# Last causal attention by quarters of 64 queries, probabilities as stationary operand and values with a column of ones as moving operand

**Profiler page.** The page is one execution under the profiler, slowest core; times in us unless marked ns, Lnnn a source line. Parts: engine busy times, 40 slices in busy tenths (PEclk is TensorE's granted clock), DMA queues, the critical chain, the costliest instruction groups (busy, mean ns, idle before and its releaser), DMA issues.

```text
span 500.3 us, 10813 instructions; the slowest of 8 cores (492.2 to 500.3 us)
## 1 busy us (share of the span) xinstructions
PE 412.5 (82%) x3951; PEld 298.1 (60%) x3951; DVE 335.6 (67%) x825; ACT 270.8 (54%) x574; POOL 281.1 (56%) x559
## 2 busy tenths in 40 slices
PE   0565869999999899799999999897967776699865
PEld 0233535555448687788777868576643355467754
DVE  7886797877327638489998767863652857957130
ACT  2243636665635266298667695675743353385612
POOL 4999983765400124657958868998882644023310
PEclk9977898999999999799999999998997897879995
DMA  7660025000000000000000200040054142000000
GB/s 189 159 172 6 2 59 79 1 0 1 1 0 1 2 0 1 3 0 2 0 1 3 42 1 3 2 90 4 5 109 91 23 96 44 1 4 3 5 4 10
DMA packets 20988, 15.27 MB, mean 31 GB/s; under 512 B 7044, under 2 KB 19660, under 8 KB 20936
## 3 DMA queue, kind: packets, MB, share of 16 engines
q1 hardware_dynamic: 20408, 14.22, 13.7%
q10 hardware_dynamic: 528, 0.36, 0.4%
HBM read 12.32 MB, written 2.10 MB: 29 GB/s over the span
## 4 chain that ended last, share of the span: by engine, by line
PE 45%; POOL 18%; DVE 15%; ACT 9%; issue 6%; DMA 4%; SPq 2%; ACTq 0%; POOLq 0%
PE psum L1753 5%; PE psum L2007 5%; PE psum L1838 4%; PE psum L1636 4%; PE psum L1686 4%; PE psum L1702 4%; DVE arena L1544 3%; POOL rs L848 3%; DMA arena<-scr_key_parts 2%; POOL hv L859 2%; POOL hv L863 2%; PE psum L1662 2%; PE psum L1852 2%; ACT arena L1266 2%; PE psum L1823 2%
## 5 line engine op out<-in xcount | busy, mean ns | idle before, releaser
L848 POOL TENSOR_TENSOR rs<-ve,mhalf 128x2 f32<-128x2 f32 (+1 forms) x58 | 40.7, 701 | 71.6 <-DVE ve L1357 71.6
L1544 DVE TENSOR_REDUCE arena<-psum 128x2 f32<-128x1024 f32 x40 | 46.6, 1217 | 16.9 <-PE psum L1951 12.4
L1001 POOL TENSOR_SCALAR_AFFINE_SELECT arena<-arena 16x32 f32<-16x32 f32 x128 | 21.7, 203 | 53.4 <-ACT arena L1266 53.4
L1266 ACT ACTIVATE arena<-psum 128x1024 f32<-128x1024 f32 (+1 forms) x40 | 33.6, 902 | 31.2 <-PE psum L1984 31.2
L1636 PE MATMUL psum<-WguT,xqT 128*128 128x352 f32 x128 | 46.6, 507 | 2.2 <-ACT xqT L1061 1.5
L859 POOL TENSOR_TENSOR hv<-hv,hm 128x352 f32<-128x352 f32 x32 | 29.5, 943 | 27.7 <-ACT hm L1038 27.6
L2007 PE MATMUL psum<-arena 128*32 128x128 f32 (+7 forms) x768 | 39.6, 254 | 3.8 <-issue 3.3
L2007 PEld LDWEIGHTS psum<-arena 128*32 128x32 f32 x768 | 34.0, 115 | 9.7 <-issue 8.8
L2007 PE MATMUL psum<-arena,ones 128*32 128x128 f32 (+7 forms) x768 | 38.9, 254 | 0.3 <-issue 0.3
L1636 PEld LDWEIGHTS psum<-WguT,xqT 128*128 128x128 f32 x128 | 25.0, 207 | 16.1 <-issue 5.2
L1686 PE MATMUL psum<-arena 128*128 128x512 f32 x64 | 30.5, 618 | 4.9 <-DVE X L1402 4.9
(11 more groups left out here) (186 smaller groups left out, 1082.0 us busy)
## 6 DMA issues: line engine op xcount, KB each, us to landing
scr_key_parts<-arena SPq DMA_DIRECT2D x8, 192.0 KB, 2.8
arena<-scr_key_parts SPq DMA_DIRECT2D x8, 192.0 KB
arena<-in_c_key_rows_dram SPq DMA_DIRECT2D x8, 128.0 KB
arena<-scr_key_parts SPq DMA_DIRECT2D x8, 128.0 KB
arena<-in_L_attn_Wk_dram SPq DMA_DIRECT2D x2, 448.0 KB
arena<-in_L_attn_Wq_dram SPq DMA_DIRECT2D x2, 448.0 KB
arena<-in_L_attn_Wv_dram SPq DMA_DIRECT2D x2, 448.0 KB
X<-in_L_attn_src_dram SPq DMA_DIRECT2D x3, 256.0 KB, 5.6
```

Of the source, the lines that this page charges most:

```text
L848: last = v.tensor_tensor(r, ve[:, u, t:t + tiles], mhalf[:, :].to_broadcast([P, tiles]), ALU.pow)
L1266: v.activation(pr[:, slot(n), :, 0:w], both(("scores", n))[0][:, :, 0:w], ACT.Exp).then_inc(s_p, 1)
L1544: v.tensor_reduce(MXD[:, hf, g, :] if pp == GP else MXP[:, hf, g, pp, :, m], both(("max", hf, g, pp, m))[0], AX_X, ALU.max).then_inc(s_mxd, 1)
```

**Old kernel.**

| | before |
|---|---|
| device time, median of 3 runs | 498.3 us (497.92 to 500.89) |
| span of the profiled execution | 500.3 us on the slowest core (cores 492.2 to 500.3) |
| busy: PE, DVE, POOL, ACT | 412.5, 335.6, 281.1, 270.8 us |
| mean granted TensorE clock, core 0 | 0.930 |
| second scores (L1984): 384 matmuls, PE busy | 14.24 us |
| maxima (L1544): 40 reductions, DVE busy | 46.6 us, 1217 ns each |
| normalising (L1573, L1576), DVE busy | 7.6 and 4.6 us |
| first scores (L1943), on the page | 96 matmuls, 17.2 us |
| subtraction of the weights' last row (`less_row`) | three steps on POOL, within the first 100 us |
| POOL busy in 0 to 50 us, PE busy there | 41.19 us, 22.13 us |

**Reference program.**

```python
x = x + 0.5 * _L0_ffn_ref(_layernorm(x), w_gate, w_up, w_down)        # fp4 gated FFN, width 352
x = x + _L0_attn_ref(_layernorm(x), Wq, bq, Wk, bk, Wv, bv, Wo, ...)  # linear attention (elu + 1), 16 heads of 64, and FFN
x = x + 0.5 * _L0_ffn_ref(_layernorm(x), w_gate, w_up, w_down)
x = x + 0.5 * _L1_ffn_ref(_layernorm(x), w1, b1, w2, b2)              # relu FFN, width 512
x = x + _L1_attn_ref(_layernorm(x), Wk, bk, Wv, bv, Wf, bf)           # causal attention, below
x = x + 0.5 * _L1_ffn_ref(_layernorm(x), w1, b1, w2, b2)

def _L1_attn_ref(x, Wk, bk, Wv, bv, Wf, bf):          # 16 heads; queries and keys of 8, values of 32
    Q = _split_heads(x, H)
    K = _split_heads(x @ Wk + bk, H)
    V = _split_heads(x @ Wv + bv, H)
    scores = jnp.einsum('bhqd,bhkd->bhqk', Q, K) + mask       # causal
    attn = jax.nn.softmax(scores, axis=-1)
    o = jnp.einsum('bhqk,bhkd->bhqd', attn, V)
    o = o.transpose(0, 2, 1, 3).reshape(B, S, -1)
    return x + jax.nn.gelu(o, approximate=False) @ Wf + bf
```

**Change tried.** The last attention goes by quarters of 64 queries instead of halves of 128, so quarter n needs only the key chunks 0 to n. The two pairs of heads of a group share the two halves of a bank's partitions in the first scores. In the values step the probabilities are the stationary operand (64 or 32 columns) and the values the moving one, 33 columns wide: column 33 is ones, which gives the sum of the row; this makes 640 matmuls of what were 768 for values and 768 for sums. The output has queries on the partitions, is normalised by one reciprocal of 2 columns and one multiplication per group, and is turned once per quarter (`o_turn`) before the gelu; the rows of `eWf` and `ebv` are loaded in the matching order. Second scores are 640 matmuls of up to 64 columns (384 of up to 128 before).

Buffers are laid out so that keys, values and probabilities of the last attention no longer share space with what lives until the end of the linear attention's queries; steps that waited for this (`scores` for `q3`, `out_add`, `y_norm`) now wait for `mix_out` alone. For that the norm of x ahead of the linear attention is no longer kept for all tiles but made a second time per group (`n1`), `Eb` is gone (exponentials are written in place), and `Kb` has three buffers. The subtraction of the weights' last row, a GpSimd step with broadcast loads, becomes a matmul with the identity less its last column, copied by ScalarE. The scheduler's tables of priorities are replaced by new ones.

```diff
+QW = OWN * TPC
+QUARTERS = QUERIES // QW
-STRIPS = [[(0, 1, 2, 3, 4, 6), (5, 7)], [(0, 1, 2, 3), (4, 5, 6, 7), (8, 9, 10, 11, 12, 14), (13, 15)]]
-PER_GROUP = [GP * (len(x) - 1) + 1 for x in STRIPS]
+OF_A_PAIR = [[], [range(8)], [range(8)], [range(8), range(8, 16)]]
+OF_A_GROUP = [[range(4)], [], [range(8, 12)], []]
+PER_GROUP = [GP * len(x) + len(y) for x, y in zip(OF_A_PAIR, OF_A_GROUP)]
...
-RINGS = (4, 8)
+SLOTS = 4
...
     for kb in strip:
-        off = OWN * max(kb - TPH * hf, 0)
+        off = OWN * max(kb - TPC * qd, 0) // VD * VD
         found.append((hp, kb, off, at))
-        at += P - off
+        at += QW - off
...
 # scheduler
-add(("less_row", p), ("less_row", p - 1))
+add(("less_row", p), banks=2)
...
+add(("n1", g), ("out_norm", g - 2), ("mix_out",))
+add(("out_add", g), ("mix_out",), ("z3", g), ("n1", g), banks=1)
...
-for m in range((hf + 1) * CHUNKS // HALVES):
-    for pp in range(GP) if m < last_chunk(hf) else (GP,):
-        add(("max", hf, g, pp, m), ("load_keys", m), ("split_own", hf), banks=2)
+for m in range(qd + 1):
+    add(("max", qd, g, m), ("load_keys", m), ("split_own", qd), banks=2)
...
-add(("scores", n), ("turn_max", hf, g), ("q3", GROUPS - 1), ("out_add", GROUPS - 2),
-    *[("y_norm", GROUPS - 1)] * hf, ("values", slot_before(n)), banks=2,
+add(("scores", n), ("turn_max", qd, g), ("mix_out",), ("values", slot_before(n)), banks=2,
...
 # DVE
-for pp in range(GP):
-    n = me.did(v.tensor_copy(MXP[later, hf, g, pp, :, last_chunk(hf)],
-                             MXD[P // 2 * pp:P // 2 * pp + P // 2, hf, g, :]))
...
-me.wait(me.did(v.reciprocal(DN[k % 2], o[:, P:2 * P])))
-for a in range(2):
-    r, other = slice(64 * a, 64 * a + 64), slice(64 - 64 * a, 128 - 64 * a)
-    last = v.tensor_tensor(GT[r, g, P * hf:P * hf + P], o[r, 0:P], DN[k % 2][other, :], ALU.mult)
+o = o[:, 0:GP * (VD + 1)].rearrange("p (a d) -> p a d", d=VD + 1)
+me.wait(me.did(v.reciprocal(DN[:, k % 2, :], o[:, :, VD])))
+v.tensor_tensor(ON[g // 2][:, at:at + GP * VD].rearrange("p (a d) -> p a d", d=VD), o[:, :, 0:VD],
+                DN[:, k % 2, :].unsqueeze(2).to_broadcast([P, GP, VD]), ALU.mult).then_inc(s_on, 1)
...
 # PE, first scores
-n = P // 2 if pp == GP else P
-for a in range(P // n):
+for pp in range(GP):
+    hp, to = GP * g + pp, slice(QW * pp, QW * pp + QW)
     for par in range(2):
         r = slice(HALF_ROWS * par, HALF_ROWS * par + rows)
-        last = mm(o[to, par, :], QS[r, hp, P * hf + at:P * hf + P], KK[m][r, hp, :], start=True,
+        last = mm(o[to, par, :], QS[r, hp, QW * qd:QW * qd + QW], KK[m][r, hp, :], start=True,
...
 # PE, values
 for hp, kb, off, at in pieces:
-    for sums in range(2):
-        for par in range(2):
-            h = 2 * hp + par
-            i = (h + GP * sums) % GH
-            last = mm(bank(b)[VD * i:VD * i + VD, P * sums + off:P * sums + P],
-                      ones1[:, 0:VD] if sums else V[kb // TPC][:, kb % TPC, h, :],
-                      pr[:, slot(n), par, at:at + P - off], start=(kb == 0 and hp % GP == 0),
-                      stop=group_end(n), skip_group_check=True)
+    to = (VD + 1) * (hp % GP)
+    for par in range(2):
+        last = mm(bank(b)[QW * par + off:QW * par + QW, to:to + VD + 1], pr[:, slot(n), par, at:at + QW - off],
+                  V[kb // TPC][:, kb % TPC, 2 * hp + par, :], start=(kb == 0 and hp % GP == 0),
+                  stop=group_end(n), skip_group_check=True)
...
+def o_turn(qd):
+    hf, b = qd // QPH, banks[bank_of["o_turn", qd]]
+    pe.wait_ge(s_on, HGROUPS * (qd + 1))
+    b.free(pe)
+    for k in range(2):
+        last = nc.tensor.transpose(bank(bank_of["o_turn", qd])[:, P * k:P * k + P], ON[k][:, :], ident[:, :])
...
+def less_row(k):                      # PE; ScalarE copies the result to Wk, Wq, Wv
+    for n in range(2):
+        last = mm(bank(b + n), less[:, :], Wraw[k][:, 512 * n:512 * n + 512], start=True, stop=True)
```

More of the change, by code:

```diff
@@ L109 @@
 SOONER = {
[L110 to L114, removed]
@@ L116 @@
+    "row_max": 230, "split": -775, "split_own": -209, "store_parts": 183, "turn_max": -2, "values": -5, "weights": 72,
+    "wf": -103, "x1_turn": 1025, "x_norm": 150, "x_quant": 12, "x_stats": 2, "x_turn": 356, "y_norm": 57, "z": 1290,
+    "z1": -357, "z_turn": 144,
 }
 SINGLE = {
-    ('x_quant', 0): 100, ('down', 3): 17, ('e_v', 14): -8, ('g', 5): 300, ('out_norm', 5): 8, ('g', 13): 8,
-    ('d_add', 4): -3, ('values', 25): -3, ('hidden', 0): -8, ('out_add', 7): 3, ('ff0', 0): -50, ('scores', 13): 50,
@@ new lines @@
+    ('out_add', 5): -20, ('q2', 1): -50, ('down', 5): -300, ('split', 3): 5, ('q1', 3): -8, ('d_norm', 6): 8,
+    ('n_norm', 12): 20, ('mix_out',): -90, ('e_v', 8): -20, ('ff0', 5): 3, ('scores', 22): 128, ('d_out', 9): -20,
+    ('row_max', 0, 3): -20, ('z1', 1): -3, ('x_norm', 12): 120, ('gate_up', 14): -3, ('down', 2): 8, ('ff1', 6): 300,
+    ('scores', 38): 20, ('x_stats', 4): -20, ('values', 13): 8, ('values', 30): 20, ('clear', 23): 300,
+    ('e_turn', 3): 303, ('x_stats', 13): 440, ('z1', 6): -3, ('x_quant', 7): 50, ('k', 8): 20, ('e_norm', 0): 20,
@@ new lines @@
+    ('out_norm', 4): 300, ('max', 2, 2, 2): 50, ('n_norm', 13): -3, ('q0', 3): -20, ('values', 34): -128,
+    ('h_quant', 6): -3, ('split', 1): -300, ('scores', 37): -3, ('scores', 1): -50, ('hidden', 12): 300,
+    ('gate_up', 6): -303, ('x_quant', 4): -20, ('e_v', 11): 3, ('ff1', 7): 50, ('scores', 26): 100,
+    ('d_turn', 9): -300, ('add_stats', 0): 5, ('q0', 6): 3, ('x1_turn', 1): 8, ('hidden', 10): -350,
+    ('d_hidden', 9): -8, ('z_turn', 3): 8, ('values', 33): 50, ('wf', 1): -20, ('values', 38): 300,
@@ new lines @@
+    ('n_turn', 11): 120, ('row_max', 1, 2): -3, ('h_turn', 22): 70, ('h_turn', 26): -8, ('d_turn', 0): -20,
+    ('d_add', 2): 300, ('clear', 0): 3, ('clear', 3): -140, ('x_turn', 10): -50, ('turn_max', 2, 1): 308,
+    ('max', 3, 1, 3): 8, ('clear', 34): -120, ('values', 20): -20, ('d_add', 3): 3, ('e_stats', 6): 20,
+    ('hidden', 21): -308, ('mix_sums',): 3, ('clear', 20): -20, ('add_stats', 3): 300, ('max', 3, 2, 2): 50,
+    ('h_turn', 27): 300, ('hidden', 16): 3, ('n_turn', 0): -123, ('scores', 12): 8, ('k', 12): -50, ('z2', 3): 40,
@@ new lines @@
+    ('n_turn', 12): 120, ('scores', 2): -120, ('n1', 3): 28, ('add_stats', 1): 50, ('add_stats', 11): 20,
+    ('max', 1, 1, 1): 20, ('max', 3, 0, 3): -50, ('z1', 3): -120, ('e_turn', 2): 8, ('row_max', 3, 0): 8,
+    ('scores', 24): 120, ('store_parts', 0): -300, ('z0', 0): 120, ('q0', 4): 50, ('values', 29): 120,
+    ('e_v', 10): -8, ('ff1', 3): -8, ('x_stats', 15): -6, ('h_turn', 21): -50, ('turn_max', 2, 3): 5,
+    ('h_turn', 23): -120, ('gate_up', 2): 50, ('den_turn', 6): -300, ('h_quant', 9): 8, ('scores', 0): 3,
@@ new lines @@
+    ('row_max', 3, 2): -20, ('e_v', 13): -120, ('y_add', 6): 120, ('scores', 28): -50, ('d_hidden', 2): -3,
+    ('values', 14): -20, ('clear', 7): -300, ('turn_max', 1, 2): 300, ('x_quant', 12): 240, ('n_norm', 15): 50,
+    ('values', 10): 8, ('hidden', 15): 3, ('norm', 2, 0): -120, ('q2', 6): 3, ('d_add', 8): -120,
+    ('max', 0, 1, 0): -3, ('add_stats', 12): 20, ('scores', 9): -3, ('split', 2): 123, ('z1', 7): -8,
+    ('store_parts', 3): -3, ('max', 2, 2, 1): 120, ('values', 1): -3, ('q3', 0): 50, ('norm', 2, 2): -50,
@@ L125 @@
+    ('scores', 7): 120, ('clear', 14): 120, ('den_turn', 7): 3, ('e_stats', 0): 20, ('h_turn', 18): -20,
+    ('load_keys', 0): 20, ('d_turn', 2): 3, ('x_norm', 15): 20,
 }
@@ L178, in build @@
         head_of = sb("head_of", [P, PAIRS, H])
+        less = sb("less", [P, P])
+        brow = sb("brow", [P, P])
         onesb = sb("onesb", [P, P], BF16)
-        ebv = sb("ebv", [P, HGROUPS])
-        ones1 = sb("ones1", [P, P])
+        ebv = sb("ebv", [P, FJ])
         mhalf = sb("mhalf", [P, 1])
@@ L256, in build @@
         ksc = cb([PAIRS])
[L258 to L268, removed]
+        VALUES = cb.at[0]
+        V = [cb([TPC, H, VD + 1]) for _ in range(CHUNKS)]
+        V_END = cb.at[0]
+        PROBS = cb.at[0]
+        pr = cb([SLOTS, 2, CH])
+        PROBS_END = cb.at[0]
         QT = [cb([PAIRS, GRP]), cb([PAIRS, GRP])]
         HT = [cb([FJ, GRP]), cb([FJ, GRP])]
-        QUERIED_END = cb.at[0]
         AT = cb.at[0]
@@ L280, in build @@
         zp = [cb([GRP], BF16), cb([GRP], BF16)]
-        LATE = cb.at[0]
+        AT_END = cb.at[0]
+        LESS = cb.at[0]
+        KK = [cb([PAIRS, CH], BF16) for _ in range(CHUNKS - 1)]
+        LESS_END = cb.at[0]
+        QS = cb([PAIRS, QUERIES], BF16)
+        xeT, kf = cb([GRP]), cb([GRP])
+        kr = cb([GRP])
+        parts = cb([3, CH], BF16)
+        qT, qr = cb([QUERIES]), cb([QW])
+        qparts = cb([2, COMBOS, QW], BF16)
+        MXP = cb([2, 2, CHUNKS])
+        MXH = cb([2], BF16)
+        MXS = cb([2, 2])
+        mp = cb([2, P], BF16)
+        GT = cb([FJ, QUERIES])
+        DN = cb([2, GP])
         WR_N = 6 * D + GI
@@ L287, in build @@
```

(121 more changed lines are left out.)

385 lines of the change are left out of this document (187 added, 198 removed).

**After the run.** The kernel now needs 8.1% more time.

| | before | after |
|---|---|---|
| device time, median | 499.6 us (4 runs, 497.92 to 501.02) | 540.8 us (4 runs, 539.04 to 543.68) |
| ratio | | 1.0809, 95% interval 1.0753 to 1.0865 |
| span of the profiled execution | 500.3 us | 539.8 us (cores 532.4 to 539.8) |
| PE busy | 412.5 us | 463.8 us |
| mean granted clock, slowest core | 0.930 | 0.842 |

The change is 41 us slower, on all eight cores. A correction to the description of the change: counted in the source, the 640 value matmuls replace 768 (384 for values, 384 for sums); 768 and 768 are counts of trace records. On the two chips of the last two experiments the kernel before itself took 503.8 to 537.7 us, partly in a slower state of the chip, so their times are read only roughly.

What follows compares the result with a forecast made beforehand. TensorE was taken to bound the kernel up to 350 us and in the last attention, with waits on key stores and loads between. Sum: 498.3 - 9 - 3 + 2 = 488.3 us; predicted 488 us, range 477 to 503.

Steps and rivals of the forecast that it cites:

- The swap of operands leaves TensorE about even: Last attention: value matmuls fall from 40.05 to 29 to 38 us; more score matmuls give 5 to 9 us back.
- the saving: Value matmuls of the last attention: 2 to 11 us saved by 640 matmuls at 45 to 60 ns each.
- Early quarters fill half of the 18 idle us: TensorE, 350 to 425 us: score and value work from behind 417.7 us moves into idle time, 9 us gained.
- VectorE's normalising goes, and the start is eased: Most of VectorE's 12 us of normalising goes and the row subtraction leaves GpSimd at the start: 3 us gained.
- Turning the outputs and more gelus: End of the kernel: the turn of outputs and eight shorter gelus cost 2 us.
- The way to the other side: 64-column float loads cost 80 ns, values 51 us, scores 9 us more; about 510 us. Slower by over 1%: 0.17.

Runs made afterwards that it cites:

- the last two experiments: Changed kernel plus filler matmuls: four of 512 columns ahead of each second-score cell, 558.6 and 583.5 us; two of 128 behind each value pair, 557.3 and 566.4 us.

**Why the prediction was wrong.**

**The main cause of the measured 41 us is TensorE's clock.** With the probabilities stationary, each value matmul loads 64 columns and moves only 33. Once the clock had fallen in a pause at 396 us, a queue of these matmuls, busy 21 to 24 of every 25 us, did not raise it again, and on the slowest core TensorE ran at 1.2 GHz for nearly all of the last 140 us. When the same kernel moved each value operand twice, with the same loads, order and outputs, the granted clock from 400 to 500 us rose from 0.50-0.57 to 0.73-0.91. TensorE was then busy 84.4 us instead of 112.9 from 400 us to the last value matmul, and the time fell from 540.8 to 517.6 us (8.1% above the kernel before, then 3.0%): 23 of the 41 us back, for more work. Moved four times, the clock was 0.86 to 1.00. With the old form of the values in the new quarters (534.2 us) it was 0.66 to 0.93. With loads, order and outputs held fixed, the low clock followed the narrow moving operand.

By the Trainium skill, "TensorE: Matmul & The Clock Gate", Part 1, the clock has the two levels 1.2 and 2.4 GHz and is set by how busy the engine has recently been. The fall after the pause at 396 us agrees; that a busy engine is at the high level does not, if busy is what the profile calls busy: with TensorE busy 5.00 of 5.00 us from 425 to 430 us and again from 430 to 435 us the clock read 0.50. The measurement decides.

Point by point:

- *The swap of operands leaves TensorE about even: 29 to 38 us of value matmuls instead of 40.* This step failed, and it carried the result. They took 72.4 us. The prediction took the clock as given, while in these runs it changed with what the value matmuls moved. It also priced each of the 640 matmuls of the source with a bit over one record's load (45 to 60 ns), where a float matmul is two records: 1280 records after against 1536 before, not 640 against 1545. At full clock the new form cost 40 ns a record at its start and 33 ns in one core of a kernel with wide filler matmuls added, so 42 to 51 us in all: even at best, with none of the saving. At the half clock it cost 54 to 58 ns, and everything else in the stretch pays as well: the second scores took 19.3 us, and the same 640 matmuls 14.6 us once the values were moved twice.
- *Early quarters fill half of the 18 idle us between 350 and 425 us, 9 us gained.* Failed. The first values do come at 382 instead of 405 us, and the exponentials begin at 373 instead of 402 us. But up to 400 us that is only 5.8 us of value and second-score matmuls, and other work went behind 400 us in exchange: the last projections of values, done by 400 us before, went on until 454 us, and with the last of keys they take 5.3 us there instead of 1.1. Even with its clock mostly back (values moved twice) TensorE had 84.4 us of work between 400 us and the last value matmul at 501 us; the kernel before had 65.1 us there, and was done at 482 us.
- *VectorE's normalising goes, and the start is eased, 3 us.* The normalising fell from 12.2 us to 6.3 us (16 reciprocals of 170 ns, 16 products of 224 ns), but from 425 to 450 us VectorE was busy only 1.15 of 25 us: in that stretch TensorE was the limit, and free time on VectorE bought nothing. On the chain of waits the normalising is small in both kernels: the last reciprocal is 0.97 us of it before, 0.18 us after. The start did gain, though the subtraction of the last row, moved from GpSimd, is 7.5 us of matmuls between 17 and 25 us: the products of keys and values of the linear attention end at 144.8 instead of 148.5 us. It was lost again by the last store of key parts, at 412.9 instead of 403.7 us.
- *Turning the outputs and more gelus cost 2 us at the end.* Not seen, and small: from the last value matmul to the end it is 16.0 us, 18.4 before; the first half's output projection, which began at 481.7 us before, now begins at 472.6 us, ahead of the last values.
- *The way to the other side* was named as slow loads at 80 ns a matmul and 510 us. The price was right for full clock (two records of 40 ns, 51 us in all), but the clock, which cost the most, was not in it.

What stays open: with values moved twice the kernel is still 13 us above the kernel before on the same chip (517.6 against 504.3 us). Its value matmuls take 55.5 us instead of 40.1, and the subtraction of the last row 7.8 us that TensorE did not have before; that these two are the rest was not tried. Nor do these runs settle what exactly raises the clock. Filler matmuls of 512 columns, in bursts ahead of the scores, left it at 0.50 on the slowest core (558.6 us); filler of 128 columns behind every pair of value matmuls brought it to a mean of 0.64 there from 425 to 525 us, and the kernel took 557.3 us at least.

**What to carry to other kernels.**

Before swapping operands, compare what a matmul loads with what it moves, and price it at both clock levels: here, with 64 columns loaded and 33 moved, the clock did not come back after a pause, and every other matmul of the stretch paid with it. Moving the 33 columns twice cost nothing that could be seen at full clock and gained 23 us, so a form that uses this room (wider values, several outputs at once) is worth a trial; none was run here. Count records and source matmuls apart, and see what the moved work pushes out before counting an idle stretch as free.

**What the runs showed of the hardware.**

- TensorE can stay at 1.2 GHz while the profile shows it busy without a pause, here with mostly float matmuls that load 64 columns and move 33:

```profile
425.00:430.00 5.00, 5.00 (x106) 0.50 0.06 11
430.00:435.00 5.00, 5.00 (x107) 0.50 0.01 3
```

In the run with filler in bursts, whose filler moves 512 columns, the slowest core shows it as well: busy 25.00 of 25.00 us from 500 to 525 us at 0.50.

- The same float matmul (load mostly 128 x 64, move 33) cost 33 ns a record at clock 0.98 and 56 ns at 0.50, in two cores of one run; moving 66 columns cost 36 to 39 ns at 1.00, moving 132 columns 64 to 65 ns (19.75 us over 308 records). The Trainium skill, "TensorE: Matmul & The Clock Gate", Part 2, step ①, has the time of a load scale with its columns. The trace agrees in direction, not in proportion: in the changed kernel from 376 to 396 us, at full clock, the mean time of a float load was 110 ns for 32 columns, 136 ns for 64 and 190 ns for 128. As the price of a record did not rise from 33 to 66 moved columns, the load is the likelier limit there, and the movement at 132; this was not taken apart further.
- With 2560 records of value matmuls of 32 loaded and up to 64 moved columns TensorE was busy only 16.3 to 17.0 of every 25 us from 400 to 500 us, and 15.0% of the chain of waits was time for which the profile shows no cause.
